# Shared-weight low halves moved to VectorE, and smaller score, inner-tile and router work on TensorE, in a cross-attention and mixture-of-experts kernel

## What was changed

All fourteen low halves of the shared weights are made on VectorE, one instruction each, at set places: eight around the score copies of batch 0, four later in batch 0, two in the probes of batch 1. ScalarE makes the eight high halves around the score copies, and the other six after batch 0's layer norm; the loads of the eight units stand ahead of x in the queue. The scores come from one projection, with the product of both weights, in place of two. The last inner tile packs its 64 low rows into the unused rows, so that two matmuls do in place of three. The router's high and low halves stand side by side, so that one matmul makes both products of the high half of x. In batches 1 to 3 one step of the shared network stands between the copy of the flag and its reading, and in the ScalarE order the second probe count (and before it two copies of the shared output) comes ahead of the sigmoids.

```diff
-        units.append(([("s_down", None, SH_ROWS[q], 0, D)], SD_HI + q * D, SD_LO + q * D, D, SH_ZERO[q]))
+        rows = [SH_ROWS[q]] if q < SC - 1 else [SI - SH_TAIL, SI - SH_TAIL]
+        units.append(([("s_down", None, row, 0, D) for row in rows], SD_HI + q * D, SD_LO + q * D, D, SH_ZERO[q]))
...
+    wqk = sb("wqk", [P, C])
+    rwT = sb("rwT", [P, KD, 2 * E], F16)
...
-        for n in range(EARLY_DVE):
+        for n in range(EARLY):
...
-        units = iter(range(EARLY, SECOND))
-
-        def early_lo(n):
-
-            src, hi, lo, cols, zero = UNITS[n]
-            st = staged(n)[0]
-            pool.wait_ge(s_ehi, n + 1)
-            link(pool.tensor_scalar(st, st, WS, 1.0, ALU.mult, ALU.mult))
-            pool.tensor_tensor(W[:, lo:lo + cols], st, W[:, hi:hi + cols], ALU.subtract).then_inc(s_elo, 1)
+        pool.memset(tail_lo[0:P - SH_TAIL, :], 0.0)
+        link(pool.memset(hS[0:P - SH_TAIL, 1, SC - 1, :], 0.0))
+        link(pool.memset(hS[32:33, 1, SC - 1, :], 1.0))
+        pool.memset(hS[0:1, 1, SC - 1, :], 1.0).then_inc(s_const, 1)
+        units = iter(range(RANKED, SECOND))
...
-                for n in range(EARLY_DVE, 5):
-                    early_lo(n)
...
-            if b == 1:
-                split_some(SC - 2)
-            if b == 0:
-                for n in range(5, EARLY):
-                    early_lo(n)
...
-            if b == 0:
-                split_some(2)
...
-        act.activation(wqT[:, :], bank[0][:, 0:C], ACT.Copy).then_inc(s_wTc, 1)
-        act.activation(wkT[:, :], bank[0][:, C:2 * C], ACT.Copy).then_inc(s_wTc, 1)
+        act.activation(wqk[:, :], bank[0][:, 0:C], ACT.Copy).then_inc(s_wTc, 1)
...
         def proj(b):
             act.wait_ge(s_cT, 2 * b + 2)
-            act.activation(qT[:, :], bank[0][:, :], ACT.Copy).then_inc(s_cTc, 1)
             act.activation(kT[:, :], bank[1][:, :], ACT.Copy).then_inc(s_cTc, 1)
...
+            if q == SC - 1:
+                act.activation(hS[rows, 1, q, :], sgt[rows, q % 2, :], ACT.Copy, scale=HS / XW)
             act.activation(hS[rows, 0, q, :], sgt[rows, q % 2, :], ACT.Copy, scale=HS / XW).then_inc(s_hhi, 1)
...
         context_T(0)
         early_hi(0)
+        early_hi(1)
         proj(0)
-        early_hi(1)
+        early_hi(2)
+        early_hi(3)
         for t in range(TB):
             scores(0, t)
-        early_hi(2)
+            early_hi(4 + t)
         count(0, 0)
         small_inputs()
         def first_batch():
-            count(0, 1)
-            early_hi(3)
-            early_hi(4)
-            count(0, 2)
-            early_hi(5)
-            early_hi(6)
-            count(0, 3)
+            for it in range(1, PROBES):
+                count(0, it)
             apply_ln(0)
+            split_some(SC)
             for t in range(TB):
                 sig_scores(0, t)
             context_T(1)
-            early_hi(7)
             proj(1)
-            split_some(SC)
 
         def later_batch(b):
-            for t in range(TB):
-                sig_scores(b, t)
-            count(b, 1)
             if b > 1:
                 shared_out(b - 2, 2, ys[:, 2, :])
                 shared_out(b - 2, 3, ys[:, 3, :])
+            count(b, 1)
+            for t in range(TB):
+                sig_scores(b, t)
             count(b, 2)
...
-        pe.transpose(bank[0][:, 0:C], below[:, 0:C], ident[:, :])
-        pe.transpose(bank[0][:, C:2 * C], below[:, C:2 * C], ident[:, :]).then_inc(s_wT, 1)
+        pe.matmul(bank[0][:, 0:C], below[:, 0:C], below[:, C:2 * C], start=True, stop=True).then_inc(s_wT, 1)
...
         def proj(b):
-            pe.wait_ge(s_cTc, 3 * b + 1)
-            pe.matmul(bank[0][:, :], wqT[:, :], qT[:, :], start=True, stop=True)
-            pe.matmul(bank[1][:, :], wkT[:, :], qT[:, :], start=True, stop=True).then_inc(s_cT, 1)
+            pe.wait_ge(s_cTc, 2 * b + 1)
+            pe.matmul(bank[1][:, :], wqk[:, :], qT[:, :], start=True, stop=True).then_inc(s_cT, 1)
...
-            pe.matmul(bank[t % 2][:, :], qT[:, t * P:(t + 1) * P], kT[:, :], start=True, stop=True).then_inc(s_sim, 1)
+            pe.matmul(bank[t % 2][:, :], kT[:, t * P:(t + 1) * P], qT[:, :], start=True, stop=True).then_inc(s_sim, 1)
...
-                o = bank[0][:, t * E:(t + 1) * E]
+                o = bank[0][:, 2 * t * E:2 * (t + 1) * E]
                 for c in range(KD):
                     xh, xl = (xT[:, s, c, t * P:(t + 1) * P] for s in range(2))
-                    pe.matmul(o, xh, rwT[:, 0, c, :], start=(c == 0), stop=False)
-                    pe.matmul(o, xh, rwT[:, 1, c, :], start=False, stop=False)
-                    last = pe.matmul(o, xl, rwT[:, 0, c, :], start=False, stop=(c == KD - 1))
+                    pe.matmul(o, xh, rwT[:, c, :], start=(c == 0), stop=False)
+                    last = pe.matmul(o, xl, rwT[:, c, :], start=False, stop=(c == KD - 1))
...
-                pe.matmul(o, hh, wl, start=False, stop=False)
-                done = pe.matmul(o, hl, wh, start=False, stop=(q == SC - 1))
+                if q < SC - 1:
+                    pe.matmul(o, hh, wl, start=False, stop=False)
+                    done = pe.matmul(o, hl, wh, start=False, stop=False)
+                else:
+                    done = pe.matmul(o, hl, wl, start=False, stop=True)
...
-        for n in range(EARLY_DVE):
+        for n in range(4):
...
+                if b == 0:
+                    weight_lo(4 + t)
...
+            else:
+                weight_lo(7)
...
+            if b == 1 and it == 1:
+                weight_lo(12)
+            if b == 1 and it == 2:
+                weight_lo(13)
...
+            if b == 0:
+                weight_lo(8)
+                weight_lo(9)
...
             link(dve.tensor_copy(badi[:, :], bad[:, 1:2]))
+            if b:
+                shared_hidden(b - 1, 3)
+            else:
+                weight_lo(10)
             missed = dve.value_load(badi[0:1, 0:1], min_val=0, max_val=1)
...
+            else:
+                weight_lo(11)
...
-            dve.tensor_copy(lg[:, tiles, :], bank[0][:, 0:TB * E].rearrange("p (t e) -> p t e", t=TB)).then_inc(s_lgc, 1)
+            halves = bank[0][:, 0:2 * TB * E].rearrange("p (t s e) -> p t s e", t=TB, s=2)
+            link(dve.tensor_copy(lg[:, tiles, :], halves[:, :, 0, :]))
+            dve.tensor_tensor(lg[:, tiles, :], halves[:, :, 1, :], lg[:, tiles, :], ALU.add).then_inc(s_lgc, 1)
...
-            if b:
-                shared_hidden(b - 1, 3)
```

More of the change, by code:

```diff
@@ L88 @@
 EARLY = 2 * KD
-EARLY_DVE = 2
 PER_EXPERT = KD + DC
@@ L161, in build @@
     below = sb("below", [P, S])
-    sdb = sb("sdb", [1, 2, D], F16)
     ident = sb("ident", [P, P])
     ident16 = sb("ident16", [P, P], F16)
-    wqT = sb("wqT", [P, C])
-    wkT = sb("wkT", [P, C])
-    rwT = sb("rwT", [P, 2, KD, E], F16)
+    wqk = sb("wqk", [P, C])
+    rwT = sb("rwT", [P, KD, 2 * E], F16)
     bias = sb("bias", [P, 2, SC])
@@ L200, in build @@
     eqh = marks[:, 4 * NT * BLOCKS:6 * NT * BLOCKS].rearrange("p (a b) -> p a b", a=2 * NT)
+    tail_hi, tail_lo = (W[:, at + (SC - 1) * D:at + SC * D] for at in (SD_HI, SD_LO))
     xg = [t[:, :].bitcast(F16) for t in (qT, kT)]
@@ L316, in build @@
     s_ehi = sem("s_ehi")
-    s_elo = sem("s_elo")
     s_key = sem("s_key")
@@ L348, in build @@
     block = es.enter_context(nc.Block())
-    N_CONST = 10
+    N_CONST = 11
     @block.sync
@@ L359, in load @@
             at = 0
+            if n == RANKED - 1:
+                for half, (name, _, row, col, cols) in enumerate(UNITS[n][0]):
+                    sp.dma_start(place[half * SH_TAIL:(half + 1) * SH_TAIL, 0:cols], dram[name][row:row + SH_TAIL, :]).then_inc(loaded, 16)
+                return
             for name, _, row, col, cols in UNITS[n][0]:
@@ L380, in _ @@
                     sp.dma_start(bias[:, n, q:q + 1], v[SH_ROWS[q]:SH_ROWS[q] + P, :]).then_inc(d_in, 16)
-        for n in range(EARLY_DVE, RANKED):
+        for n in range(EARLY, RANKED):
             load(n)
@@ L387, in load_ranked @@
             if last >= SECOND:
-                sp.wait_ge(s_wloD, EARLY_DVE + last - SECOND + 1)
+                sp.wait_ge(s_wloD, RANKED + last - SECOND + 1)
             elif last >= RANKED:
-                sp.wait_ge(s_wlo, last - EARLY + 1)
+                sp.wait_ge(s_wlo, last - RANKED + 1)
             place, loaded = staged(n)
@@ L472, in split_lo @@
                 last = pool.memset(W[0:zero, lo:lo + cols], 0.0)
[L473 to L479, removed]
             last.then_inc(s_wlo, 1)
@@ L623, in small_inputs @@
             act.wait_ge(s_wT, 2)
-            act.activation(rwT[:, 0, :, :], bank[2][:, 0:KD * E].rearrange("p (c e) -> p c e", c=KD), ACT.Copy, scale=WS).then_inc(s_wTc, 1)
+            act.activation(rwT[:, :, 0:E], bank[2][:, 0:KD * E].rearrange("p (c e) -> p c e", c=KD), ACT.Copy, scale=WS).then_inc(s_wTc, 1)
             act.wait_ge(d_in, 16 * (3 + 2 * SC))
```

(32 more changed lines are left out.)

## The program it belongs to

```python
# x: (4, 512, 512), ctx: (4, 512, 128); 8 experts, the best 2 for each token
Q, K = ctx @ Wq.T, ctx @ Wk.T                           # 4 heads of 32
sim = einsum('bhnd,bhmd->bnm', Q, K) / (sqrt(32) * 4)     # summed over the heads
mask = sim >= 153rd largest of its row
A = sigmoid(sim) * mask
A = (A + A.T) / 2
g = sigmoid(gamma)
x = x + (1 - g) * layernorm(x) + g * A
y = layernorm(x)
logits = y @ router_w.T                                   # softmax, top 2, weights normalised
moe = sum over the 2 experts of w_e * (silu(y @ gate_e) * (y @ up_e)) @ down_e        # inner size 352
shared = (silu(y @ s_gate + b) * (y @ s_up + b)) @ s_down + b                         # inner size 704
out = x + moe + shared
```

## Where the time went without the edit

| what | value |
|---|---|
| median of 3 runs | 562.3 us (561.99 to 563.84) |
| the profiled execution: time, span | 559.94 us, 558.2 us |
| busy: TensorE matmul, VectorE, ScalarE, GpSimd | 469.5, 347.9, 233.5, 211.6 us |
| chain that ended last, share of the span | TensorE 44%, VectorE 34%, issue 8%, GpSimd 6%, DMA 4% |
| 20 to 40 us: VectorE, GpSimd busy; granted TensorE clock | 18.70, 9.34 us; 0.55 |
| 120 to 140 us: TensorE, VectorE busy | 20.00, 18.68 us |
| 400 to 420 us: TensorE, VectorE busy | 20.00, 10.16 us |

### Its profile

One profiled execution on the slowest core, in us unless ns is written; L12 is line 12 of the kernel. 1 busy time (PEld: TensorE's weight loads), 2 busy tenths in 40 slices (PEclk: granted clock), 3 DMA queues, 4 the chain that ended last, 5 costly groups with the idle time before them and its releaser, 6 DMA issues.

```text
span 558.2 us, 9546 instructions
## 1 busy us (share of the span) xinstructions
PE 469.5 (84%) x2914; PEld 266.2 (48%) x2915; DVE 347.9 (62%) x884; ACT 233.5 (42%) x411; POOL 211.6 (38%) x259
## 2 busy tenths in 40 slices
PE   5202358799999999898998989999999999999970
PEld 2100233354544454444465556666666666666640
DVE  1799789999899989881895555455454532223210
ACT  3447165624962486135341544444444422222220
POOL 0262078004400340035096425454454545544441
PEclk9756678899999999899998999999999999999996
DMA  6900160003710342027323867767778644544451
GB/s 166 315 1 0 69 222 31 2 20 113 169 21 2 113 80 35 1 94 133 105 74 106 226 174 190 197 177 175 194 185 188 132 94 77 92 94 75 77 93 24
DMA packets 36926, 60.51 MB, mean 108 GB/s; under 512 B 6153, under 2 KB 16649, under 8 KB 36882
## 3 DMA queue, kind: packets, MB, share of 16 engines
q0 software_dynamic: 10384, 23.34, 23.0%
q1 hardware_dynamic: 26498, 36.60, 20.4%
HBM read 37.64 MB, written 22.28 MB: 107 GB/s over the span
## 4 chain that ended last, share of the span: by engine, by line
PE 44%; DVE 34%; issue 8%; POOL 6%; DMA 4%; ACT 2%; DVEq 1%; SPq 0%; POOLq 0%; ACTq 0%
PE bank L1085 4%; PE bank L1084 4%; PE bank L1083 4%; PE bank L1059 4%; PE bank L1061 4%; PE bank L1063 4%; PE bank L1064 4%; PE bank L1062 4%; PE bank L1060 4%; DVE stats L1161 3%; DVE sgt L1362 3%; PE bank L1045 3%; DVE hS L1351 2%; POOL W L500 2%; PE bank L1072 2%
## 5 line engine op out<-in xcount | busy, mean ns | idle before, releaser
L927 PE MATMUL bank<-xT,W 128*128 128x512 f16 x176 | 68.7, 391 | 6.8 <-DVE sgt L1362 6.8
L928 PE MATMUL bank<-xT,W 128*128 128x512 f16 x176 | 68.4, 389 | 0.0
L929 PE MATMUL bank<-xT,W 128*128 128x512 f16 x176 | 68.2, 388 | 0.0
L558 POOL DMA_INDIRECT out_dram<-xb,sidx x35 | 56.9, 1625 | 29.8 <-POOL sidx L557 28.7
L1476 DVE TENSOR_TENSOR hS<-bank,hS 128x384 f16<-128x384 f32 x35 | 19.5, 557 | 73.4 <-ACT hS L805 69.3
L1471 DVE SCALAR_TENSOR_TENSOR xb<-bank,sgt 128x352 f32<-128x352 f32 x35 | 18.3, 524 | 54.7 <-ACT sgt L799 54.7
L799 ACT ACTIVATE sgt<-bank 128x352 f32<-128x352 f32 x35 | 16.2, 463 | 86.3 <-PE bank L1064 86.3
L489 POOL TENSOR_TENSOR rstd<-pw 128x4 f32<-128x4 f32 x12 | 15.2, 1270 | 85.0 <-DVE pw L1170 84.9
L813 ACT ACTIVATE xb<-bank,wcol 128x512 f32<-128x512 f32 x35 | 24.0, 687 | 54.9 <-PE bank L1085 50.4
L1059 PE MATMUL bank<-W,xT 128*128 x140 | 43.8, 313 | 0.2
L1061 PE MATMUL bank<-W,xT 128*128 x140 | 43.8, 313 | 0.0
(11 more groups left out here) (243 smaller groups left out, 1094.1 us busy)
## 6 DMA issues: line engine op xcount, KB each, us to landing
xn_dram<-W SPq DMA_DIRECT2D x16, 256.0 KB, 2.0
out_dram<-W POOLq DMA_DIRECT2D x12, 256.0 KB, 5.0
stage<-L_ffn_down_w_in SPq DMA_DIRECT2D x12, 256.0 KB
sim<-L_ffn_down_w_in SPq DMA_DIRECT2D x12, 256.0 KB
stage<-L_ffn_gate_w_in SPq DMA_DIRECT2D x16, 176.0 KB
stage<-L_ffn_up_w_in SPq DMA_DIRECT2D x16, 176.0 KB
sim<-L_ffn_gate_w_in SPq DMA_DIRECT2D x16, 176.0 KB
sim<-L_ffn_up_w_in SPq DMA_DIRECT2D x16, 176.0 KB
```

The source lines that it names most:

```text
L927: pe.matmul(o, wh, xT[:, 0, c, :], start=(c == 0), stop=False)
L928: pe.matmul(o, wh, xT[:, 1, c, :], start=False, stop=False)
L929: last = pe.matmul(o, wl, xT[:, 0, c, :], start=False, stop=(c == KD - 1))
```

## Measured

New time over old: 0.973, so faster.

The kernel after takes 547.83 us (median of 4 runs, 545.96 to 549.41), against 562.14 us before (4 runs on the same chip); the ratio is 0.973, with an interval of 0.969 to 0.978. The prediction was 546 us, 538 to 555. The profiled execution took 547.91 us, its span is 546.2 us.

A forecast was written before the change was run, and what follows sets the result against it. VectorE was taken to bound most of the first 240 us, TensorE the routed stage from about 320 us. The sum was 562.3 - 8 - 7 - 1 = 546 us, between 538 and 555 with 8 chances in 10.

The forecast's parts named there:

- Batch 0, forecast minus 8 us: Batch 0: net minus 8 us, from stretched VectorE operations (some 9 us together) coming back, less the cost of moved units.
- nearly all of the held-up time comes back: Batch 0, VectorE: ten operations stretched by some 9 us together; with the work gone from GpSimd, nearly all returns.
- The first eight units: Batch 0, score phase: eight units on VectorE, 0.9 us per 128x704 unit, fall where it waits for copies and loads.
- the score phase no gain: Batch 0, score phase: VectorE takes eight units while waiting for copies and loads; no gain was counted.
- four more units fall in waits: Later in batch 0: four units fall in VectorE's waits, 1.5 us for the reduced flag and 1.3 for its queue.
- The way to slower that the prediction feared: Batch 0 stalls on early weight loads ahead of x, units miss VectorE's waits: some 10 us, 567 us; slower 0.06.
- Batches 1 to 3, forecast minus 7 us: Batches 1 to 3: half of the sum behind batch 0 counted, as TensorE is nearly full there: minus 7 us.
- 4 us of hold-ups back in batch 1: Batch 1, VectorE: about 4 us of stretched time comes back, and 1.4 us is paid for two units.
- some 2 us for each batch from the new order: Batches 1 to 3: some 2 us each, from a shared step in the 1.3 us queue wait and an earlier probe count.
- the halving: Batches 1 to 3: TensorE can follow (cuts some 3 us per batch) but is nearly full, so half the sum counts.
- all savings reach the end as a shift: Routed last stage, from about 320 us, TensorE-bound and not touched: what the attention batches save should reach the end.
- the last term: The ends: a further saving of 1 us, the minus 1 in the sum.

## Afterwards

### Why the prediction was right

**The main cause.** While GpSimd ran a scaling or a subtraction that reads on-chip memory, a VectorE operation that reads two tensors there stood still until it ended; an operation of 128x4 elements then took up to 1.5 us in place of 0.16. Before, such hold-ups added 9.7 us to batch 0 (1.6 of them on two operations with one tensor and constants, the rest on operations with two tensors) and 5.0 us to batch 1, in the search for the thresholds, which is one long chain on VectorE. After, they add 0.3 us. Putting twelve useless pairs of the same GpSimd operations, a scaling and a subtraction, into the kernel after, on which nothing waits, brought the time to 561.67 us from 547.83; twelve pairs of fills, a fifth shorter, which read nothing, left it at 548.62 us. That shows the cause, and that it is neither GpSimd's queue nor who makes the low halves.

The Trainium skill, SBUF — State Buffer, section "Who interferes with whom", says that a VectorE instruction with two inputs there contends with a GpSimd instruction that reads it, not with one that only writes it. The runs agree: the same predicated copy took 1.51 us under a subtraction and 0.17 us under a fill. The same page of the Trainium skill, section "SBUF: two separate sides", says that the engine that comes second is blocked for the whole of the other's instruction. The runs agree: with the low halves back on GpSimd a held copy began 0.03 us after GpSimd's subtraction and ended 0.03 us after it.

**Batch 0, forecast minus 8 us: 9.9 measured,** to the first mask, which is the operation behind the threshold search. The step "nearly all of the held-up time comes back" held: it went from 9.7 to 0.3 us. The first eight units cost little, since VectorE was busy 10.5 us instead of 5.6 in the first 20 us and still began its first probe at 20.5 us instead of 22.9. The forecast gave the score phase no gain; it gave one: the last statistics of the scores ended at 17.5 instead of 18.4 us, with one projection and one copy less ahead of them (18.0 with an unused projection put back).

The step "four more units fall in waits" failed in the main. The 1.5 us wait for the reduced flag went without them, because GpSimd's all-reduce began 0.1 us after the flag instead of 1.8; with the low halves back on GpSimd, and no unit in that place, VectorE did not wait for it either. So the two units put there cost their 1.3 us in full. The third, of 0.69 us, shortened the queue wait only from 1.33 to 1.02 us, and the fourth, behind the first mask, the wait for a power only from 1.2 to 1.0 us. That the lost wait paid for the units is luck; why the all-reduce began late before stays open.

The way to slower that the prediction feared, a batch 0 that stalls on loads because the unit loads stand ahead of x, did not come: from 14 to 52 us VectorE's longest waits were 1.0 us for its queue and 0.9 us for a power.

**Batches 1 to 3, forecast minus 7 us: 7.4 measured, but not by the prediction's own sum.** Its terms behind batch 0 add to 4 - 1.4 + 3 x 2 = 8.6 us, and half of that is 4.3 and not 7; with 4.3 the forecast would have been 549 us. The prediction expected 4 us of hold-ups back in batch 1 (5.0 measured, less two units of 0.7; from first mask to first mask 2.6 us show, as after the change the mask lies behind a step of the shared network of 1.3 us), and some 2 us for each batch from the new order. The latter was right for batches 2 and 3: with the old order alone put back they took 57.2 and 57.1 us again instead of 54.9, and the kernel 552.51 us; batch 1 took 52.4 instead of 52.6. The step that failed is the halving: "TensorE is nearly full there, so I count half", with the matmul cuts as what lets it follow. With all three cuts undone the batches took the same 52.5, 54.8 and 54.8 us and the kernel 546.13 us. TensorE's busy time was then 99.5 of 100 us, from 100 to 200 us, and it still cost nothing: its waits from 80 to 225 us, most of them for VectorE, fell from 8.3 to 3.7 us, so some were left even then. Busy said full where there was slack. The Trainium skill, Trainium Kernel Development and Optimization, section "Performance Expectations", says that matmul busy time tells little of how near the limit a kernel is, since matmuls are pipelined. The run agrees, with its 99.5 us.

**What the forecast had wrong at the end: part of the gain is lost behind the batches.** The prediction let all savings reach the end as a shift, and added 1 us for the ends. In the two profiles 17.3 us were won at the last mask and 17.5 at the first expert block (323.62 against 306.09 us), and 12.0 at the end of the span. So the last term had the wrong sign: of the 17.3 us the part behind the batches lost 5.3 by the spans of the profiles, and 3.0 by the medians. That the total came out near is in part luck, since the attention batches gave 2.3 us more than forecast (17.3 for 15) and the ends 4 to 6 us less. In the expert stage, whose work is the same, TensorE waited 4.5 us in the first block, at whose start the last of the first expert's weights came in, instead of 3.0. The transposes of the first blocks' hidden rows, from the timeline of TensorE, before and then after:

```profile
323.62 0.55 PE L1072 MATMUL bank<-ident,xb 128*128 128x128 f32 x3 [3.03 <-DVE xb L1471]
330.15 0.49 PE L1072 MATMUL bank<-ident,xb 128*128 128x128 f32 x3
```

```profile
306.09 0.56 PE L1049 MATMUL bank<-ident,xb 128*128 128x128 f32 x3 [4.54 <-DVE xb L1467]
314.10 0.49 PE L1049 MATMUL bank<-ident,xb 128*128 128x128 f32 x3
```

The next block came after 8.0 us instead of 6.5; the granted clock was 0.50 in part of it, and 1.00 before. About 65 us later, by the chain of waits, a gather that stood behind late scatters cost another 1.9 us; the rest are smaller slips. From the first of these transposes to the last scatter the stage took 228.1 us against 222.9. How much of this belongs to the change stays open: the profiled execution of before was 2.2 us below its own median, and the medians are 14.3 us apart, 2.3 more than the spans. In the kernel after and the five variants of it the stage took 225.4 to 229.6 us.

**How the 14.3 us add up.** Low halves back on GpSimd alone cost 6.5 us (554.33), the old order alone 4.7 us (552.51); by the ratios to the kernel before, these two are 5.5 and 5.6 us, with intervals of some 3 us each way. The matmul cuts gave nothing that can be measured. The other 3 us were not isolated. They seem to lie in batch 0, where the earlier high halves and the single projection act: with the low halves back on GpSimd the first mask still came at 53.58 us, not at 60.04, and hold-ups were 6.2 us, not 9.7.

### What to carry to other kernels

Look in the timeline for tiny operations that take many times what their twins take, and put the other engine's timeline beside them: if both end together, the work on the "free" engine is paid by the busy one, and 0.9 us on VectorE can be cheaper than 2.3 us on GpSimd. Before counting on less work for an engine that shows 98% busy, as TensorE did here from 100 to 200 us, ask which engine the chain of waits of that stretch names; here it was VectorE, and the small waits (1.1 us at a queue, 0.8 for a count, 0.6 behind DMAs) were worth more than all matmul cuts. And a gain at the end of one stage is not yet one of the kernel: 17.5 us at the start of the expert stage were 12.0 at its end in the two profiles.

### What the runs showed of the hardware that I had not expected

A fill on GpSimd, which reads nothing, still held up VectorE operations with one tensor and constants (1.08 against 0.17 us for 128x2), while those with two tensors kept their time.

Reading a value from memory into VectorE's queue leaves the engine idle for 1.0 to 1.4 us; operations issued ahead of the reading can run inside that time, but not all of it is there for them. With two operations put there, 1.4 us together, no wait was left in batches 1 to 3; with one of 0.69 us, in batch 0, 1.02 us of 1.33 were left.

TensorE's granted clock fell to 0.50, the lower level of 1.2 GHz, in the first expert block of the kernel after. Windows of 2 us of it (behind the window's length TensorE's busy time, the granted clock third from the end):

```profile
303.00:305.00 2.00, 0.00 (x0) 0.00 (x0) 1.19 (x2) 1.61 (x3) 0.00 (x0) 1.00 1.11 290
305.00:307.00 2.00, 0.91 (x9) 0.91 (x10) 1.03 (x2) 0.34 (x2) 0.00 (x0) 0.87 0.99 375
307.00:309.00 2.00, 2.00 (x11) 1.20 (x10) 1.80 (x3) 1.52 (x3) 0.62 (x2) 0.50 0.38 138
```

The engine had been idle for 4.5 us ahead of it, and the clock fell between 306 and 307 us, after the work had come back at 306.1 us. Before, with a wait of 3.0 us at the same place, it stayed at 1.00. The wait alone doesn't tell which: with the old matmul work put back a wait of 2.9 us was followed by the fall, and with the old order put back one of 3.2 us was not.
